# One more tile of lookahead in a fused adapter, attention and sparse feed-forward kernel

## The diff under test

Step i now makes the condition, the projections and the ratio terms of tile i + 2, and finishes the front of tile i + 1. The head takes tile 2's condition and projections as well and the whole of the old first step; the last step but one (`late_step`) has no projections left. Two buffers for the ratio terms alternate by tile (`tops`, `bottoms`); `x1_hi` and `x1_lo` share memory with `xc_hi` and `xc_lo` to make room, and tile 2 borrows free parts of `sparse` and `mag`. The gate and up weights are split by output half, in the order gate 0, up 0, gate 1, up 1, and the second halves and the down weights are split later. `keep_warm` stays with 30 matmuls at the start. Every engine's order changes; PE's is shown whole for the head and one step, DVE's for the head in its core.

```diff
-        kvs = sb("kvs", [P, KH, NT])
-        kcs = sb("kcs", [P, KH, NT])
-        x1_hi, x1_lo = (sb(f"x1_{s}", [P, KH, NT], F32R) for s in ("hi", "lo"))
+        x1_hi, x1_lo = xc_hi, xc_lo
+        tops = sb("tops", [P, 2, KH, NT])
+        bottoms = sb("bottoms", [P, 2, KH, NT])
...
-            (raw_gate[:, 0], gate_hi[:, 0], gate_lo[:, 0], gate_in, 16),
-            (raw_gate[:, 1], gate_hi[:, 1], gate_lo[:, 1], gate_in, 16),
-            (raw_up[:, 0], up_hi[:, 0], up_lo[:, 0], up_in, 16),
-            (raw_up[:, 1], up_hi[:, 1], up_lo[:, 1], up_in, 16),
+            (raw_gate[:, :, :, 0:P], gate_hi[:, :, :, 0:P], gate_lo[:, :, :, 0:P], gate_in, 16),
+            (raw_up[:, :, :, 0:P], up_hi[:, :, :, 0:P], up_lo[:, :, :, 0:P], up_in, 16),
+            (raw_gate[:, :, :, P:], gate_hi[:, :, :, P:], gate_lo[:, :, :, P:], gate_in, 16),
+            (raw_up[:, :, :, P:], up_hi[:, :, :, P:], up_lo[:, :, :, P:], up_in, 16),
...
             def step(i):
-                t = i + 1
-                cond(t)
+                t, u = i + 1, i + 2
+                cond(u)
                 gate_up(i, 0)
-                project(t, "k0")
-                project(t, "q0")
-                project(t, "k1")
-                project(t, "q1")
+                project(u, "k0")
+                project(u, "q0")
                 gate_up(i, 1)
-                project(t, "v0")
-                project(t, "v1")
+                project(u, "k1")
+                project(u, "q1")
                 gate_up(i, 2)
-                down(i - 1, 1)
+                project(u, "v0")
+                project(u, "v1")
                 gate_up(i, 3)
                 gate_up(i, 4)
-                out_proj(t)
                 gate_up(i, 5)
+                out_proj(t)
                 gate_up(i, 6)
+                down(i - 1, 1)
                 lora_in(t)
                 gate_up(i, 7)
                 adapted(t)
                 down(i, 0)
...
             def head():
-                keep_warm(front_bank(0, "cond0"), 38)
+                keep_warm(front_bank(0, "cond0"), 30)
                 cond(0)
...
+                cond(1)
                 project(0, "q1")
-                cond(1)
-                keep_warm(front_bank(1, "k0"), 14, emptied=freed(0, "k0"))
                 project(1, "k0")
                 project(1, "q0")
+                cond(2)
                 project(1, "k1")
                 project(1, "q1")
                 project(1, "v0")
                 out_proj(0)
-                keep_warm(front_bank(0, "xa"), 14, emptied=freed(1, "k0"))
                 project(1, "v1")
+                project(2, "k0")
                 lora_in(0)
+                project(2, "q0")
                 adapted(0)
-                keep_warm(gate_ps[:, 0], 10, emptied=freed(0, "xa"))
+                project(2, "k1")
+                project(2, "q1")
+                project(2, "v0")
+                project(2, "v1")
+                gate_up(0, 0)
...
+                adapted(1)
+                gate_up(1, 0)

             head()
-            first_step()
-            for i in range(1, TILES - 1):
+            step_1()
+            step_2()
+            step_3()
+            for i in range(4, TILES - 2):
                 step(i)
+            late_step(TILES - 2)
             last_step()
```

The head of DVE, from the LoRA input of tile 0 to the first hidden product, in the new order (some of these lines stood elsewhere in the head before):

```diff
...
+                mask_lora(0)
+                split_weight(7)
+                xa_lo_part(0)
+                k_scan(1, 1)
+                kv_product(1)
+                h2_lo_part(0, 0)
+                h2_lo_part(0, 1)
+                phi_sums(2, 0)
+                kv_scan(1, 0)
+                kv_scan(1, 1)
+                ratio_terms(1)
+                split_weight(8)
+                ratio(1)
+                hidden(0, 0)
```

More of the change, by code:

```diff
@@ L485, in gate_up @@
                 if is_first(i) and b == 0:
-                    pe.wait_ge(w_ready, GATE_UP_SPLIT)
-                    pe.wait_ge(*freed(AHEAD, "q1"))
+                    pe.wait_ge(*freed(NEXT, "q1"))
+                if is_first(i) and j == 0:
+                    pe.wait_ge(w_ready, GATE_UP_SPLIT[m])
                 def gate(ks):
@@ L552, in last_down, with step_1 @@
                             last.then_inc(down_made, 1)
[L554 to L565, removed]
-                down(0, 0)
-            def step(i):
+            def step_1():
+                cond(3)
+                gate_up(1, 1)
+                gate_up(1, 2)
+                project(3, "k0")
+                project(3, "q0")
+                down(0, 0)
+                project(3, "k1")
+                project(3, "q1")
+                gate_up(1, 3)
+                project(3, "v0")
+                project(3, "v1")
+                gate_up(1, 4)
+                gate_up(1, 5)
+                out_proj(2)
+                down(0, 1)
+                gate_up(1, 6)
+                lora_in(2)
+                gate_up(1, 7)
+                adapted(2)
+                down(1, 0)
@@ new lines, in step_2 @@
+            def step_2():
+                cond(4)
+                gate_up(2, 0)
+                gate_up(2, 1)
+                project(4, "k0")
+                project(4, "q0")
+                gate_up(2, 2)
+                project(4, "k1")
+                project(4, "q1")
+                gate_up(2, 3)
+                project(4, "v0")
+                project(4, "v1")
+                gate_up(2, 4)
+                gate_up(2, 5)
+                out_proj(3)
+                down(1, 1)
+                gate_up(2, 6)
+                lora_in(3)
+                gate_up(2, 7)
+                adapted(3)
+                down(2, 0)
@@ new lines, in step_3 @@
+            def step_3():
+                cond(5)
+                gate_up(3, 0)
+                gate_up(3, 1)
+                project(5, "k0")
+                project(5, "q0")
+                gate_up(3, 2)
+                project(5, "k1")
+                project(5, "q1")
+                gate_up(3, 3)
+                project(5, "v0")
+                project(5, "v1")
+                gate_up(3, 4)
+                gate_up(3, 5)
+                gate_up(3, 6)
+                out_proj(4)
+                down(2, 1)
+                lora_in(4)
+                gate_up(3, 7)
+                adapted(4)
+                down(3, 0)
@@ L651, in cond_hi @@
                     act.wait_ge(*made(t, f"cond{h}"))
+                    if t > NEXT and h == 0:
+                        act.wait_ge(*made(t - 2, "ada1"))
                     nc.scalar.copy(cond_split(t)[0][:, h], front_bank(t, f"cond{h}")).then_inc(xc_hi_made, 1)
@@ L713, in magnitude @@
                 act.wait_ge(hid_made, NB * i + b + 1)
+                if is_first(i) and b < MEMB + 2:
+                    act.wait_ge(phi_made, 4 * AHEAD + b // 2 * 2 + 2 if b < MEMB else 4 * (NEXT + 1))
+                if is_first(i) and b >= MEMB + 2:
+                    act.wait_ge(w_ready, ALL_SPLIT - 1)
                 nc.scalar.activation(mag[:, m, j], hid[:, m, j], ACT.Abs).then_inc(mag_made, 1)
@@ L766, in step, with step_1 @@
-            def step(i):
-                t = i + 1
-                cond_hi(t)
+            def step_1():
+                cond_hi(3)
+                silu_gate(1, 0)
+                silu_gate(1, 1)
+                exp_ln_set()
+                guess_inverse(2)
+                silu_set()
+                silu_gate(1, 2)
+                magnitude(0, 7)
+                magnitude(1, 0)
+                exp_ln_set()
+                phi_terms(3, 0)
+                phi_terms(3, 1)
+                magnitude(1, 1)
+                phi_terms(3, 2)
+                phi_terms(3, 3)
+                sparse_hi_part(0, 1, 0)
+                silu_set()
+                silu_gate(1, 3)
+                attn_hi(2, 0)
+                attn_hi(2, 1)
+                magnitude(1, 2)
+                magnitude(1, 3)
+                sparse_hi_part(0, 1, 1)
+                x1_hi_part(2, 0)
+                x1_hi_part(2, 1)
+                silu_gate(1, 4)
+                silu_gate(1, 5)
+                down_out(0)
+                silu_gate(1, 6)
+                sparse_hi_part(1, 0, 0)
+                xa_hi_part(2)
+                sparse_hi_part(1, 0, 1)
+                magnitude(1, 4)
+                magnitude(1, 5)
+                h2_hi_part(2, 0)
+                h2_hi_part(2, 1)
+                silu_gate(1, 7)
+                magnitude(1, 6)
@@ new lines, in step_2 @@
+            def step_2():
+                exp_ln_set()
+                guess_inverse(3)
+                cond_hi(4)
+                silu_set()
+                silu_gate(2, 0)
+                magnitude(1, 7)
+                exp_ln_set()
+                phi_terms(4, 0)
+                phi_terms(4, 1)
+                silu_set()
+                silu_gate(2, 1)
+                silu_gate(2, 2)
+                exp_ln_set()
+                phi_terms(4, 2)
+                phi_terms(4, 3)
+                silu_set()
```

(357 more changed lines are left out.)

296 lines of the change are left out of this document (144 added, 152 removed).

## The computation

```python
# x (128, 32, 256) f32: 4096 rows of 256
xc   = einsum('bct,bcd->bdt', x, cond_weights[itok_198])           # 32x32 mix per batch
q, k, v = split(xc @ W_qkv.T);  q, k = elu(q) + 1, elu(k) + 1       # 16 heads of 16
attn = q * cumsum(k * v) / (q * cumsum(k) + 1e-9)                   # elementwise, cumsum over 32
x    = x + attn @ W_out.T * 0.25
h2   = x @ W_ada.T + scale * (x @ A[idx].T) @ B[idx].T              # adapter per batch
h    = silu(h2 @ w_gate) * (h2 @ w_up)                              # 1024 wide
h    = keep the 2 largest magnitudes of every 4
y    = x + h @ w_down
```

## Baseline

| | |
|---|---|
| time, median of 3 runs | 443.12 us (442.11 to 443.22) |
| the profiled execution: its time, its span | 442.9 us, 441.1 us |
| TensorE (PE) busy | 431.1 us, 98% |
| VectorE (DVE) busy | 396.5 us, 90% |
| ScalarE (ACT) busy | 244.0 us, 55% |
| granted TensorE clock, mean | 0.999 |

### One profiled run, no edit

How to read it: one execution, slowest core, us unless ns; L and a number is a source line. 1 busy time by engine, 2 the same in 40 slices (tenths; PEclk the granted TensorE clock), 3 DMA queues, 4 the chain that set the end, 5 groups by cost and what they waited for, 6 DMA issues and landing times.

```text
span 441.1 us, 5326 instructions
## 1 busy us (share of the span) xinstructions
PE 431.1 (98%) x1953; PEld 346.2 (78%) x1956; DVE 396.5 (90%) x489; ACT 244.0 (55%) x371; POOL 15.0 (3%) x20
## 2 busy tenths in 40 slices
PE   8999899999999999999999999999999999999995
PEld 3776578888788887888878887888878888788885
DVE  1699989989989999899999899899998999999896
ACT  3558364556635864547727566458646477175341
POOL 5000000000001000100001000010001000010010
PEclk9999999999999999999999999999999999999999
DMA  5960402010023100330023200231013100030012
GB/s 137 310 232 22 129 1 95 1 54 1 0 96 49 54 1 22 90 86 1 1 95 48 55 1 1 96 48 55 0 41 77 26 3 0 0 49 0 1 23 73
DMA packets 18009, 22.88 MB, mean 52 GB/s; under 512 B 5392, under 2 KB 11088, under 8 KB 17984
## 3 DMA queue, kind: packets, MB, share of 16 engines
q1 hardware_dynamic: 15104, 17.44, 12.0%
q0 software_dynamic: 2176, 4.26, 6.4%
q10 hardware_dynamic: 704, 0.85, 0.7%
HBM read 14.23 MB, written 8.32 MB: 51 GB/s over the span
## 4 chain that ended last, share of the span: by engine, by line
PE 80%; DVE 14%; issue 4%; ACT 2%; DVEq 0%; ACTq 0%
PE front_ps L381 9%; PE front_ps L383 8%; PE front_ps L382 8%; PE gate_ps L381 6%; PE gate_ps L382 6%; PE gate_ps L383 6%; PE up_ps L383 6%; PE up_ps L381 6%; PE up_ps L382 6%; PE down_ps L381 5%; PE down_ps L383 5%; PE down_ps L382 5%; PE front_ps L406 3%; PE front_ps L392 3%; DVE hid L1055 1%
## 5 line engine op out<-in xcount | busy, mean ns | idle before, releaser
L709 ACT ACTIVATE silu<-gate_ps 128x512 f32<-128x512 f32 x64 | 38.0, 596 | 69.8 <-PE gate_ps L383 69.6
L381 PE MATMUL gate_ps<-h_lo,gate_hi 128*128 128x512 f32 x128 | 50.5, 395 | 0.8 <-ACT silu L709 0.6
L382 PE MATMUL gate_ps<-h_hi,gate_lo 128*128 128x512 f32 x128 | 49.8, 389 | 0.0
L383 PE MATMUL gate_ps<-h_hi,gate_hi 128*128 128x512 f32 x128 | 49.8, 389 | 0.0
L381 PE MATMUL up_ps<-h_lo,up_hi 128*128 128x512 f32 x128 | 49.8, 389 | 0.0
L382 PE MATMUL up_ps<-h_hi,up_lo 128*128 128x512 f32 x128 | 49.8, 389 | 0.0
L383 PE MATMUL up_ps<-h_hi,up_hi 128*128 128x512 f32 x128 | 49.8, 389 | 0.0
L381 PE MATMUL down_ps<-sparse,wd_hi 128*128 128x512 f32 (+1 forms) x120 | 45.9, 383 | 0.3 <-DVE sparse L1063 0.3
L382 PE MATMUL down_ps<-sparse,wd_lo 128*128 128x512 f32 (+1 forms) x120 | 45.8, 382 | 0.0
L383 PE MATMUL down_ps<-sparse,wd_hi 128*128 128x512 f32 (+1 forms) x120 | 45.8, 382 | 0.0
L1006 DVE TENSOR_TENSOR hid<-silu,up_ps 128x512 f32<-128x512 f32 x64 | 43.0, 681 | 2.7 <-PE up_ps L383 1.5
(11 more groups left out here) (183 smaller groups left out, 879.3 us busy)
## 6 DMA issues: line engine op xcount, KB each, us to landing
xcol<-in_x_cols SPq DMA_DIRECT2D x8, 512.0 KB, 4.4
xrow<-in_x_rows SPq DMA_DIRECT2D x7, 512.0 KB, 3.5
out_y<-x SPq DMA_DIRECT2D x7, 512.0 KB, 3.0
out_y<-y POOLq DMA_DIRECT2D x7, 512.0 KB, 6.2
hid<-in_w_gate SPq DMA_DIRECT2D x1, 1024.0 KB, 7.4
hid<-in_w_up SPq DMA_DIRECT2D x1, 1024.0 KB, 9.4
mag<-in_w_qkv ACTq DMA_DIRECT2D x1, 768.0 KB, 5.1
x<-in_x_rows SPq DMA_DIRECT2D x1, 512.0 KB, 5.0
```

The source lines that it names most:

```text
L381: nc.tensor.matmul(ps, w_hi, v_lo, start=start and n == 0, stop=False)
L382: nc.tensor.matmul(ps, w_lo, v_hi, start=False, stop=False)
L383: last = nc.tensor.matmul(ps, w_hi, v_hi, start=False, stop=stop and n == len(terms) - 1)
L709: nc.scalar.activation(silu[:, b % 2], gate_ps[:, b % 2], ACT.Silu).then_inc(silu_made, 1)
```

## A guess before measuring

The prediction took PE to bound the steady steps (49.97 of 50 us) and DVE the head. Its sum was 443.1 - 10.5 (warm matmuls) + 3.2 (PE waits) - 0.5 (last steps) = 435.3 us, range 431.5 to 440.5.

## Timing with the edit

New time over old: 0.9767, so faster.

The kernel after takes 432.1 us (430.55 to 432.9, 4 runs) beside 442.62 us of the kernel before on the same chip: a ratio of 0.9767, with a 95% interval of 0.975 to 0.9785, or 10.3 us less. The time lies inside the range of the prediction. (442.62 us is the median of four runs, the three known beforehand and one more.)

The account below looks back on a forecast made before the run.

Parts of the forecast that it names:

- useful matmuls took the place of warm ones in a head that DVE bounds: Head: 38 warm matmuls (8.7 us) give way to tile 2's condition and projections, some 10 us of useful work.
- The price of the warm matmuls: Head, PE: 2.97 / 13 = 0.228 us for each warm matmul, 10.5 us for the 46 dropped.
- The earlier start: Start of the head: 8 warm matmuls fewer ahead of the first condition, whose block matrix is ready at 10.6; about 1.7 us.
- DVE's position at the first blocks: Head: tile 0's h2 low part near 48 us, first hidden product near 60; DVE 2 to 3 us ahead, PE about 10.
- PE waits 2 to 3 us around the first two steps: Around the first two steps: PE waits 2 to 3 us in all until DVE catches up; 3.2 us in the sum.
- Waits for the block matrices: Head, conditions of tiles 1 and 2: the prediction names no such wait and its sum has no term for it.
- A longer pipeline gains nothing in a steady step: Steady steps: PE is the bound and tile 2's front matmuls exist anyway, so a longer pipeline gains nothing.
- The last steps may give back 0.5 us: Last steps: they have less DVE work and may give back 0.5 us.
- The rival, hidden products late in every step: Steady steps: late hidden products make PE wait 2 us in each of seven, ending at 446 us; chance of slower 0.06.

## Review

### Why the prediction was right in its outcome, and where its steps missed

**Main cause: useful matmuls took the place of warm ones in a head that DVE bounds (right).** The prediction said that tile 2's condition and projections would stand where PE had run matmuls nobody reads. Between the first condition and block 2 of tile 0 the kernel after does 9.9 us more work in 2.7 us more time: 7.2 us of the 10.3 us that the timed runs gained. Two runs show that both halves are needed. With the 38 matmuls in the middle of the head taken out of the kernel before alone, the time was 443.2 us, 0.26% slower: PE waited 3.22 and 2.59 us for DVE instead. With 38 put into the head of the kernel after, it lost 7.0 of its 10.3 us again.

**The price of the warm matmuls (slightly mis-sized).** The prediction took 0.228 us each, 2.97 us over 13, and 10.5 us for all 46. A group's length holds the drawn-out end of its last matmul. By the distance of the starts it is (2.97 - 0.38) / 12 = 0.216 us, the same as in the kernel after with 38 put in, where all 38 took 8.2 us; 46 are worth 9.9 us.

**The earlier start (mis-sized).** The eight dropped at the start were to give 1.7 us, the gap between the ready block matrix and the first condition. With those eight dropped alone the kernel took 442.1 us, a ratio of 1.0004 (0.9988 to 1.002). Both ends of that gap move from run to run, and the start of the first condition came 0.5 us earlier in the median of the profiled executions, not 1.7.

**DVE's position at the first blocks (right within 2 us).** The prediction had h2's low part near 48 us and the first hidden product near 60, late because tile 1's ratio stands ahead of it. They came at 49.8 and 61.7 us. It had DVE 2 to 3 us ahead of its old schedule there, and PE about 10. At the first hidden product DVE had 5.4 us less work left than before (346.1 beside 351.6 us busy) and was 1.9 us later, so 3.5 us ahead; PE, with 9.9 us more done at 1.1 us later, was 8.8 ahead. That hidden product ends at 62.42 us and PE, which waits for it, goes on at 62.48.

**"PE waits 2 to 3 us around the first two steps" (wrong).** From 62.5 us to the end of step 1 it lost 0.3 us. (The sum also used 3.2 us, more than the 2 to 3 of its own reasoning.) DVE did run behind and was busy for 49.63 of 50 us, but each product came just in time. The hidden products and the up products that need them, from the two timelines of the kernel after in step 1:

```profile
112.54 0.68 DVE L1298 TENSOR_TENSOR hid<-silu,up_ps 128x512 f32<-128x512 f32 x1
```

```profile
113.72 0.39 PE L401 MATMUL up_ps<-h_lo,up_hi 128*128 128x512 f32 x1
```

It ends at 113.22 us and is needed at 113.72. The lag was turned into waits by a slack averaged over a step (3.6 us in 50); what decides is the margin of each product, here 0.5 us at the narrowest. With 3.5 us of DVE work added at the start of step 1 the kernel got 2.2 us slower (1.1 to 3.3), and in the trace PE lost 3.2 us in that step: a wait of the forecast size needed DVE about that much further behind. Part of it, some 1.0 us, came by way of ACT, which freed the banks of two projections late.

**Waits for the block matrices (put at nothing without a reason).** In the kernel before, no condition behind the first waits. In the head of the kernel after those of tiles 1 and 2 wait 1.19 and 1.47 us. With the other waits of the head grown shorter, 1.0 us of loss is left beside the 8.2 us that the 38 matmuls took, and so 7.2 us of gain.

**"A longer pipeline gains nothing in a steady step" (wrong).** It gained 2.4 us behind the head: steps took 50.76 us instead of 51.2 to 51.4. In the kernel before a tile's projections, scans, ratio and output product lie in one step, and the low part of the attention result was ready at 170.34 us for an output product that began at 170.40, each step 0.2 to 0.4 us late, with 0.1 us more lost as the next matmul starts. PE had been read as full from its busy time, 49.97 of 50 us, which such waits don't lower. In the kernel after the ratio is done in the beginning of the step, and the same low part is ready at 217.1 us for an output product at 222.04. Two runs bear this out: 1.4 us of DVE work ahead of the ratio of each of six steps made the kernel before 6.6 us slower, all of it in waits at the output product; in five steps of the kernel after it made 3.4 us (3.1 without the runs in which the granted clock fell), none of it there.

**"The last steps may give back 0.5 us" (wrong, small).** From the start of the last matmul ahead of the last tile's split down product to the end, both kernels take 11.4 us (11.41 and 11.36), and both wait 1.44 us there for DVE.

**The net.** The forecast gain was 7.8 us and the measured one 10.3. Too much was put on the 38 matmuls (0.5 us), the early start (1.3) and the last steps (0.5), and nothing on the new waits in the head (1.0); the forecast waits of 3.2 us were almost absent; and 2.4 us came from steps thought to be full. With the measured terms: 7.2 in the head, 0.5 at the start, 2.4 in the steps is 10.1 us. That the sum lay within 2.5 us of the gain is in part luck, as errors of both signs, 3.3 and 5.6 us, offset each other. The rival, hidden products late in every step, did not happen; its mechanism exists, as the added DVE work shows: 1.9 of the 3.2 us stood at the up product that waited for one.

### What to carry to other kernels

Matmuls that keep the engine warm can mark time in which it waits. Taking them out gave nothing here, and pulling later, independent work into that place gave most of it (7.2 of 8.2 us), as long as the engine that bounds the stretch is not loaded ahead of what it owes next. Whether a steady step is full is seen from start-to-start distances of matmuls and from the length of the step, not from the busy share: waits shorter than the overlap don't show. And whether a second engine that runs at over 95% will hold up the first is decided by the smallest margin between a product and its use, not by the average slack. The Trainium skill (Perfetto Trace Analysis, section "Optimization Strategy") advises to look, within one regime, at the gaps of the engine in question and at the instruction that each waits for. In step 1 of the kernel after the rows of PE show no gap, and the margin of 0.5 us had to be read from the two timelines.

### What the runs showed of the hardware that was not expected

The head of the kernel after stands near a fall of TensorE's clock. In two of the four profiled kernels with this head PE waited longer for the second block matrix, and the 16 condition matmuls then took 3.35 and 3.42 us instead of 2.02. These are the kernel after with DVE work added in five steps and the one with 38 warm matmuls put in. The first (timeline of PE, then windows of PE with length, busy, PEclk, DMA):

```profile
30.91 3.35 PE L427 MATMUL front_ps<-bdiag,xrow 128*128 128x128 f32 x16 [2.34 <-issue]
```

```profile
27.00:31.00 4.00, 1.66 (x8) 1.00 0.91 307
31.00:34.30 3.30, 3.30 (x17) 0.55 0.08 30
34.30:36.00 1.70, 1.70 (x8) 0.87 0.29 30
```

The granted clock fell to 1.2 GHz behind gaps of 0.71 and 2.34 us (0.70 and 1.89 in the other), and block 2 of tile 0 was reached at 64.36 us instead of 62.48. With gaps of 0.70 and 1.47 us (the kernel after) and 0.72 and 0.50 us (3.5 us of DVE work in step 1) it did not fall. What decides between the two is not shown. Five of the twenty timed runs of the four kernels with this head had a granted clock of 0.995 or 0.996, and each was among the slowest of its kernel: 432.9 us beside 430.6 to 432.2 in the kernel after, 437.4 and 436.2 beside 434.2 and 434.3 with DVE work in five steps. The DMA share of 0.91 in the first window suggests that the block matrix waited behind the 1 MB transfers of the gate and up weights, issued at 18.9 and 19.4 us and landed 8.8 and 10.7 us later; no run tests that. At the lower clock matmuls of 512 columns came 0.43 us apart in the kernel before without its 38 warm matmuls. The Trainium skill (TensorE: Matmul & The Clock Gate, section "Wait — 56ns, not 53.3ns?") gives 426.7 ns for that distance in the cold state, and the trace agrees.
